# Edge counting interleaved with the query stage of a graph-transformer layer

## The edit

The counting has no block of its own any more. Each of the 10 token tiles of the query stage runs two of the 20 ranges on every engine: one before the transposes, one between the next queries and the output matmuls. The output of the query stage has one bank instead of two; the counting's small tiles lie in the space of an output weight that is no longer used. The fold's Wq and Wk are loaded during the query stage, into tiles that live on; its biases and bias rows, and then Wv, Wskip and Wlin, are loaded when the fold begins. In the last head of the attention, the store of group g's rows comes one group later in the queue, behind the next group's count loads.

```diff
...
-def stage_count(nc, edges, counts, fold_inputs):
+class Counting:
...
+    def __init__(self, b, edges, counts, free):
+        self.edges = edges
+        self.flat = counts.rearrange("n (s c) -> (n s) c", s=SIDES)
+        self.src_hot = b.sb("c_src_hot", [TOK, SETS, SUB, SIDE], BF16)
+        self.dst_hot = b.sb("c_dst_hot", [TOK, SETS, P, SUB], BF16)
+        self.zeros = free[0:TOK, 3, :].bitcast(BF16)[:, 0:512]
+        self.count_out = [free[:, i, :].bitcast(U16)[:, 0:SIDE] for i in range(2)]
+        self.apart = free[0:TOK, 2, :].bitcast(F16)[:, 0:SIDE]
+        self.acc = [b.ps(f"c_acc{i}", [P, 2, 512]) for i in range(2)]
...
+    def ranges(self, engine, block, between=lambda w: None):
+        bounds = [self.span(engine, 0)]
+        def window(w):
+            first, stop = bounds[0]
+            for ring in range(SETS):
+                block(w, first + SUB * ring, ring, ring == 0)
+            now, until = first + TURN, stop
+            if w + 1 < NW:
+                bounds[0] = self.span(engine, w + 1)
+            between(w)
+            with engine.Fori(now, until, TURN) as r:
                 for ring in range(SETS):
+                    block(w, r + SUB * ring, ring, False)
+        return window
+    def store(self, sp, w):
+        sp.wait_ge(self.copied, w + 1)
+        sp.dma_start(self.flat[P * w:P * (w + 1), :], self.count_out[w % 2][:, :]).then_inc(self.stored[w % 2], 16)
...
+        add_window = self.ranges(pe, add)
+        def window(w):
+            if w >= 2:
+                pe.wait_ge(self.copied, w - 1)
+            add_window(w)
+            for i, cols in enumerate(self.HALVES):
+                n = cols.stop - cols.start
+                ins = pe.matmul(acc[w % 2][:, i, 0:n], self.zeros[:, 0:P], self.zeros[:, 0:n], start=False, stop=True)
+            ins.then_inc(self.counted, 1)
+        return window
...
+        self.first_loaded = [nc.alloc_semaphore(f"f_first_loaded{i}") for i in range(2)]
+    def open(self, b):
         self.loaded = [b.sem(f"{k}_fold_loaded") for k in ("query", "value")]
+    def load_first(self, sp, gnn):
+        for i, name in enumerate(("Wq", "Wk")):
+            sp.dma_start(self.raw[i][:, :, :], gnn[name].rearrange("(c p) n -> p c n", p=P)[:, :, 0:D]
+                         ).then_inc(self.first_loaded[i], 16)
...
-        self.raw = [b.sb("f_query_raw", [P, DC, D]), b.sb("f_key_raw", [P, DC, D]), folded.raw[0], folded.raw[1]]
+        self.raw = [folded.raw[0], folded.raw[1], b.sb("f_value_raw", [P, DC, D]), b.sb("f_skip_raw", [P, DC, D])]
...
-        for w in range(4):
+        self.load_bias_row(sp, 0)
+        for w in (2, 3):
             self.load(sp, w, 0)
         self.load_lin(sp, 0)
-        self.load_bias_row(sp, 0)
...
+            inputs.load_first(sp)
...
+            sp.wait_ge(dots_done, HEADS)
...
+                if g >= 3:
+                    join.store_acc(sp, g - 3)
                 if g + 1 < NG:
                     join.load_base(sp, g + 1)
-                if g >= 2:
-                    join.store_acc(sp, g - 2)
+            join.store_acc(sp, NG - 3)
...
-        out_bank = [b.ps(f"m_out_bank{i}", [P, 512]) for i in range(2)]
+        out_bank = b.ps("m_out_bank", [P, 512])
+        counting = Counting(b, edges, counts, inputs.w_out_raw)
...
         @block.sync
         def _(sp):
-            for t in range(NT):
+            def store(t):
                 sp.wait_ge(out_copied, t + 1)
                 sp.dma_start(mixed[TOK * t:TOK * (t + 1), :], out_row[t % 2][:, :]).then_inc(stored[t % 2], 16)
+            folded.load_first(sp, gnn)
+            for t in range(NT):
+                if t:
+                    counting.store(sp, 2 * t - 1)
+                    store(t - 1)
+                counting.store(sp, 2 * t)
+            store(NT - 1)
+            counting.store(sp, NW - 1)
             for i in range(2):
                 sp.wait_ge(stored[i], 16 * NT // 2)
+                sp.wait_ge(counting.stored[i], 16 * NW // 2)
...
+            window = counting.on_scalar(act)
+            def exp(t):
+                act.wait_ge(centred, t + 1)
+                act.activation(query[t % 2][:, :], query[t % 2][:, :], ACT.Exp, scale=scale[:, t:t + 1]).then_inc(exp_done, 1)
             def out(t):
                 act.wait_ge(out_done, t + 1)
                 if t >= 2:
                     act.wait_ge(stored[t % 2], 16 * (t // 2))
                     act.wait_ge(counted, t - 1)
-                act.activation(out_row[t % 2][:, :], out_bank[t % 2][0:TOK, :], ACT.Copy).then_inc(out_copied, 1)
-
+                act.activation(out_row[t % 2][:, :], out_bank[0:TOK, :], ACT.Copy).then_inc(out_copied, 1)
+            exp(0)
             for t in range(NT):
-                act.wait_ge(centred, t + 1)
-                act.activation(query[t % 2][:, :], query[t % 2][:, :], ACT.Exp, scale=scale[:, t:t + 1]).then_inc(exp_done, 1)
+                window(2 * t)
+                if t:
+                    out(t - 1)
                 act.wait_ge(turned, t + 1)
                 act.activation(query_t[0][:, :, :].rearrange("p c n -> p (c n)"), turn_bank[:, 0:4 * TOK],
                                ACT.Copy).then_inc(turn_hi, 1)
-                if t:
-                    out(t - 1)
+                if t + 1 < NT:
+                    exp(t + 1)
+                window(2 * t + 1)
             out(NT - 1)
+            counting.take(act, NW - 1)
...
+            window = counting.on_vector(dve)
             centre(0)
             for t in range(NT):
                 dve.wait_ge(exp_done, t + 1)
@@ -2236,15 +2270,16 @@
                 link(dve.reciprocal(total[:, t % 2, :], total[:, t % 2, :]))
                 dve.tensor_tensor(heads(query[t % 2][:, :]), heads(query[t % 2][:, :]), spread(total[:, t % 2, :]),
                                   ALU.mult).then_inc(query_ready, 1)
+                window(2 * t)
                 if t + 1 < NT:
                     centre(t + 1)
                 dve.wait_ge(turn_hi, t + 1)
                 dve.tensor_tensor(query_t[1][:, :, :].rearrange("p c n -> p (c n)"), turn_bank[:, 0:4 * TOK],
                                   query_t[0][:, :, :].rearrange("p c n -> p (c n)").bitcast(F32),
                                   ALU.subtract).then_inc(turn_ready, 1)
-                if t >= 2:
-                    count(t - 2)
-            count(NT - 2)
+                window(2 * t + 1)
+                if t:
+                    count(t - 1)
             count(NT - 1)
...
-                if t >= 2:
-                    pe.wait_ge(out_copied, t - 1)
+                if t >= 1:
+                    pe.wait_ge(out_copied, t)
                 for f in range(DC):
                     for n, (x, y) in enumerate(PARTS):
-                        ins = pe.matmul(out_bank[t % 2][0:TOK, :], query_t[x][:, f, :], wt[1][y][:, f, :],
+                        ins = pe.matmul(out_bank[0:TOK, :], query_t[x][:, f, :], wt[1][y][:, f, :],
                                         start=(f == 0 and n == 0), stop=(f == DC - 1 and n == 2))
                 ins.then_inc(out_done, 1)
             queries(0)
             queries(1)
+            window = counting.on_tensor(pe)
             for t in range(NT):
+                window(2 * t)
                 pe.wait_ge(query_ready, t + 1)
                 for f in range(DC):
                     ins = pe.transpose(turn_bank[:, TOK * f:TOK * (f + 1)], query[t % 2][:, P * f:P * (f + 1)],
@@ -2288,6 +2325,7 @@
                 ins.then_inc(turned, 1)
                 if t + 2 < NT:
                     queries(t + 2)
+                window(2 * t + 1)
                 outs(t)
...
             with ExitStack() as weights:
                 fold_inputs = FoldInputs(Buffers(nc, weights), gnn, folded)
-                stage_count(nc, edges, counts, fold_inputs)
-                graph.close()
                 stage_fold(nc, fold_inputs, folded, ident, xnT, fold_bias, row_shift, value_bias, bias_dram, hidden)
...
```

More of the change, by code:

```diff
@@ L480, in _ @@
             turn(DC, len(units))
-def stage_count(nc, edges, counts, fold_inputs):
+class Counting:
     HALVES = (slice(0, 313), slice(313, SIDE))
[L487 to L515, removed]
-                for ring in range(SETS):
[L517 to L624, removed]
@@ new lines, in __init__ @@
+    def __init__(self, b, edges, counts, free):
[7 more added lines that the diff above has]
+        self.acc = [b.ps(f"c_acc{i}", [P, 2, 512]) for i in range(2)]
+        self.consts = b.sem("c_consts")
+        self.hot_ready = b.sem("c_hot_ready")
+        self.hot_used = b.sem("c_hot_used")
+        self.apart_ready = b.sem("c_apart_ready")
+        self.act_hot_ready = b.sem("c_act_hot_ready")
+        self.counted = b.sem("c_counted")
+        self.copied = b.sem("c_copied")
+        self.stored = [b.sem(f"c_stored{i}") for i in range(2)]
@@ new lines, in span @@
+    def span(self, engine, w):
```

(114 more changed lines are left out.)

## The computation

```python
edge_index = jnp.stack([src, dst])
xn = _layernorm(x, axis=-1)
x = x + _L0_gnn_ref(xn, edge_index, ...) + _L0_mix_ref(xn[None], ...)[0]
x = x + _L0_ffn_ref(_layernorm(x, axis=-1)[None], ...)[0]

# gnn: counts are used where the edges appear
alpha = jnp.einsum('ehc,ehc->eh', q[dst], k[src]) / np.sqrt(OUT_DIM)
ex = jnp.exp(alpha - amax[dst])
attn = ex / segment_sum(ex, dst)[dst]
agg = segment_sum(attn[:, :, None] * v[src], dst)

# mix: the query stage
q = jax.nn.softmax(q, axis=-1) * scale
out = jnp.einsum('bhde,bhnd->bhne', context, q)
out = jnp.einsum('bnf,cf->bnc', out.reshape(...), w_out)
```

## Where the time went without the edit

| | before |
|---|---|
| median of 3 runs | 1776.73 us (1775.28 to 1787.5) |
| profiled execution | 1785.29 us, span 1783.6 us |
| TensorE busy | 1602.9 us, 90% |
| VectorE busy | 1004.3 us, 56% |
| ScalarE busy | 579.4 us, 32% |
| mean granted TensorE clock | 0.952 |

### Its profile

How to read it: one execution, slowest core, us unless ns; L and a number is a source line. 1 busy time by engine, 2 the same in 40 slices (tenths; PEclk the granted TensorE clock), 3 DMA queues, 4 the chain that set the end, 5 groups by cost and what they waited for, 6 DMA issues and landing times. The chain is left out here.

```text
span 1783.6 us, 25498 instructions
## 1 busy us (share of the span) xinstructions
PE 1602.9 (90%) x8842; PEld 1329.7 (75%) x8842; DVE 1004.3 (56%) x2210; ACT 579.4 (32%) x1008; POOL 186.8 (10%) x182
## 2 busy tenths in 40 slices
PE   4899789889999799999999999999999872899994
PEld 3777544467776689987998889898888762788883
DVE  7236699965542455544454545445568665455553
ACT  3222377733330211222121222112233321455552
POOL 0800000000000344200000000000101002122221
PEclk9989899989999899999999999999999985899997
DMA  5600310044432433211111201111111118799996
GB/s 159 213 0 27 126 67 23 24 154 179 176 115 75 123 89 104 75 54 53 42 47 44 77 30 48 40 47 39 60 35 50 55 55 284 254 334 327 335 339 203
DMA packets 98955, 204.26 MB, mean 115 GB/s; under 512 B 5881, under 2 KB 8697, under 8 KB 97999
## 3 DMA queue, kind: packets, MB, share of 16 engines
q1 hardware_dynamic: 77238, 156.94, 26.0%
q0 software_dynamic: 8256, 19.89, 4.6%
q10 hardware_dynamic: 13399, 26.64, 4.3%
HBM read 150.22 MB, written 53.22 MB: 114 GB/s over the span
## 5 line engine op out<-in xcount | busy, mean ns | idle before, releaser
L1635 ACT ACTIVATE a_score<-a_score,a_shift 125x1254 f32<-125x1254 f32 x40 | 53.8, 1345 | 297.3 <-DVE a_shift L1729 297.3
L610 PE MATMUL c_acc<-c_src_hot,c_dst_hot 125*128 125x313 bf16 x756 | 128.6, 307 | 21.8 <-DVE c_src_hot L552 16.3
L2504 DVE TENSOR_TENSOR e_down_lo<-e_weights,e_down_hi 128x512 fp32r<-128x512 f32 x128 | 79.9, 686 | 82.6 <-ACT e_down_hi L2451 82.6
L610 PEld LDWEIGHTS c_acc<-c_src_hot,c_dst_hot 125*128 125x128 bf16 x756 | 62.2, 106 | 85.3 <-DVE c_src_hot L552 60.0
L2568 PEld LDWEIGHTS e_mid_bank<-e_rows_t,e_weights 128*128 128x128 f32 x1024 | 121.5, 195 | 3.7 <-ACT e_rows_t L2434 0.2
L2568 PE MATMUL e_mid_bank<-e_rows_t,e_weights 128*128 128x98 f32 x1024 | 121.1, 278 | 0.0
L1833 PE MATMUL a_bank_c<-xnT_hi,a_query_w_hi 128*128 (+1 forms) x320 | 94.8, 296 | 10.9 <-DVE a_query_w_lo L1695 10.9
L552 DVE TENSOR_SCALAR c_src_hot<-g_side_no,g_col 125x625 bf16<-125x625 f16 x315 | 103.4, 380 | 0.0
L1833 PE MATMUL a_bank_c<-xnT_lo,a_query_w_hi 128*128 (+1 forms) x320 | 92.6, 289 | 0.0
L1833 PE MATMUL a_bank_c<-xnT_hi,a_query_w_lo 128*128 (+1 forms) x320 | 92.4, 289 | 0.0
L1874 PE MATMUL a_bank_a<-a_value_hi,a_prob_t_hi 125*125 125x512 f32 x200 | 81.2, 406 | 0.0
(11 more groups left out here) (409 smaller groups left out, 3960.3 us busy)
## 6 DMA issues: line engine op xcount, KB each, us to landing
e_weights<-in_L_ffn_W SPq DMA_DIRECT2D x64, 1024.0 KB, 13.8
a_count<-counts_dram SPq DMA_DIRECT2D x40, 305.2 KB
a_hold<-hidden_dram ACTq DMA_DIRECT2D x18, 500.0 KB
hidden_dram<-a_hold ACTq DMA_DIRECT2D x15, 500.0 KB
slots_in_dram<-m_zero_rows SPq DMA_DIRECT2D x1, 6296.5 KB
e_rows<-slots_in_dram SPq DMA_DIRECT2D x32, 196.8 KB
f_query_raw<-in_L_gnn_Wq SPq DMA_DIRECT2D x4, 1024.0 KB
f_key_raw<-in_L_gnn_Wk SPq DMA_DIRECT2D x4, 1024.0 KB, 7.7
```

The source lines that it names most:

```text
L610: ins = pe.matmul(acc[w % 2][:, i, 0:cols.stop - cols.start], dst_hot[:, ring, :, k], src_hot[:, ring, k, cols], start=opens and k == 0, s ...
L1635: act.activation(score[t][:, :], score[t][:, :], ACT.Exp, bias=shift[:, t:t + 1], scale=SCALE).then_inc(exp_done, 1)
L2504: ins = dve.tensor_tensor(down_t[k % 2][1][:, c, :], down[k][:, c, :], down_t[k % 2][0][:, c, :].bitcast(F32), ALU.subtract)
```

## A guess before measuring

It took TensorE to bound the query stage and VectorE the counting, one after the other; 1776.7 - 20 + 3 - 11 = 1749 us, rounded to 1748, with 1730 to 1766 us in 8 of 10 cases.

## On the chip

Change in run time: -1.4%.

| | before | changed |
|---|---|---|
| median | 1780.14 us (1775.28 to 1787.5, 4 runs) | 1755.64 us (1749.52 to 1759.23, 4 runs) |
| ratio | | 0.9863, 95% interval 0.9827 to 0.9899 |
| profiled execution, span | 1785.29 us, 1783.6 us | 1749.52 us, 1747.8 us |
| mean granted TensorE clock | 0.952 | 0.963 |

The kernel is 24.5 us faster. The two profiled executions differ by more, 35.8 us of span, because the one of before is among the slower runs of its kernel and the changed one is the fastest of its own. So the difference has to be cut at fixed points of the work. (A mask is VectorE's marking of the places without an edge, once for each tile of 125 rows; the shift matmul is the fold's last step.)

What follows compares the result with a forecast made beforehand.

Steps and rivals of the forecast that it cites:

- The overlap of counting and query stage: Query stage and counting, 138 to 358 us: interleaving them takes 200 us instead of 220, 20 us gained.
- a stall of about 1 us on each of 10 tiles: Interleaved query stage and counting: about 1 us lost per tile, giving 200 us beside TensorE's 191 us of work.
- The fold's entry: Start of the fold: late 8 KB bias and bias rows, with Wv, Wskip and Wlin behind Wq and Wk, cost 3 us.
- The count loads behind the row stores: Last attention head: VectorE waits 14.8 us for queued count loads; with loads ahead of stores about 11 us goes.
- The way to a slower kernel: Each of 20 ranges leaves a 2 us emptied pipe, 40 us, and the fold waits 10 us: 1796 us; slower, chance 0.05.

## Review

### Why the prediction was right, and where its terms were off

**The cause.** The kernel became 24.5 us faster (1780.14 to 1755.64 us), and the larger part, 16 us, is the order of one queue in the last head: with that order alone put into the old kernel it took 1761.15 us, 0.990 of before, and the last head's groups took 161.5 us instead of 177.5. By medians that order alone is 19.0 us, and the rest of the change 5.5 us with overlapping intervals, so what the rest is worth is read from stretches of the traces and not from the times. The interleaving, which is nearly all of the diff, is worth 11.6 to 13.2 us up to the fold's start (212.5 us against 224.1 and 225.7), of which 5.4 to 7.1 us are overlap and 4.5 to 6.1 us the block boundary that disappeared; the fold gives 3.9 us back. -13.2 + 3.9 - 15.9 = -25.2 us.

**The forecast** was 1748 us from a sum of -20, +3 and -11 us, that is -28 us, from a base of 1776.7 us. Measured against it are -13.2, +3.9 and -15.9: the first term was too large by 7, the third too small by 5, and that these errors nearly cancel is luck. Of the 7.6 us between forecast and measurement about 3 are the terms', and 3.4 are the base, which four runs put at 1780.14 us. The range of 1730 to 1766 us held the time.

**The overlap of counting and query stage, sized at 20 us.** The forecast took TensorE's 191 us and VectorE's 182 us of work, laid one over the other, added a stall of about 1 us on each of 10 tiles, and came to 200 us for the pair. The pair's stretch fell from 219.9 to 203.9 us, but only half of that is the mechanism it described; the other half is the boundary, below. The stall was sized too small: TensorE was idle 17.9 us in the pair, 1.8 us per tile, beside 186.0 us of work. VectorE's waits come to the same: 9.4 us over the 10 tiles for ScalarE to copy the high part of the turned softmax rows, 0.9 us per tile, and another 8.5 us for TensorE to free a set of one-hots. And 2.7 us of the stretch that ended at the last copy of counts are no gain: the query stage's statistics and square root now stand behind the last range, where they lengthen the way to the fold from 5.8 to 8.6 us. Both could be read from the code: a chain of transpose, copy and low part in each tile costs VectorE what TensorE and ScalarE take for it, and a tail that follows the loop follows whatever is put into the loop.

**What was not in the argument at all: the boundary.** With the 20 ranges of the counting behind the loop over the token tiles, in the same block but not interleaved, the way from the first query matmul to the fold took 219.6 us, against 224.1 and 225.7 with a block of their own and 212.5 interleaved. TensorE's idle time before the first count matmul was 7.89 us with the boundary and 2.04 without, and the granted clock of the 17 us behind it 0.84 and 1.00; in the 5.5 us at half clock it made 21 matmuls against 30. The forecast subtracted a sum of busy times from a stretch "with the barrier between them" and so counted the boundary's end as part of the overlap; without it, the overlap it described brought 5.4 to 7.1 us.

**The fold's entry, charged at 3 us.** The size was right (3.9 us), the place half wrong. It was laid on the 8 KB biases as well as on the bias rows; the 8 KB landed while VectorE was still in a memset of 1.76 us, and cost at most 0.2 us. All of it is one wait of 3.97 us for a bias row. The entry itself also grew by 2.8 us, which the forecast did not have: that is the uncovered tail, for it stayed at 8.5 us (5.8 before) when all bias loads came early. With the bias loads issued during the query stage the fold went from 192.6 back to 188.4 us and the kernel from 1755.64 to 1750.84 us (intervals of the two ratios overlap), while the three late 1 MB loads stayed where they were and hid under the turns of Wq and Wk, as forecast.

**The count loads behind the row stores, sized at 11 us.** The wait was read rightly (14.8 us in two pieces) and discounted wrongly: part of it was expected to fall on something else. The last head lost 15.9 us, more than the wait. In the changed kernel TensorE is busy 160.6 of 161.6 us there; before, it idled over 6 us behind each wait, and around the end of the first idle time the granted clock was 0.5 for 6.8 us (1399.9 to 1406.7 us), 5.7 of them under matmuls. From the third group's second mask to the fourth's it took 45.7 us before and 39.0 changed, and from there to the fifth's 48.2 and 38.9: 6.7 and 9.3 us lost to waits of 7.3 and 7.5 us, the second with the half-clock matmuls in front of it. That this clock loss follows the wait is shown only by its going with it: it is in the one trace with the old order and in none of four with the new one.

**The way to a slower kernel** supposed that every range would begin with an emptied pipe of 2 us. It did not: VectorE fills the two sets while TensorE is in the query and output matmuls, and the idle time in the whole pair is 26.8 us for VectorE and 17.9 us for TensorE, ends included.

### What to carry to other kernels

A wait of an engine for a load that stands behind a store in the same queue was worth its whole length here, where TensorE follows that engine, and it is repaired by the order of two lines; look for it before merging stages. When two stages are merged, price three things apart: the overlap, the boundary that goes (idle time and the half clock behind it), and the tail that is now uncovered. A load that moves to a stage's entry costs only where its first reader is reached before it lands: here 4 us for a bias row, at most 0.2 us for 8 KB and nothing for 3 MB.

### What the runs showed of the hardware

- Two count loads of 305 KB, issued 0.3 us after a 500 KB store, beside another 500 KB load and four scatters on other queues, took 13.9 us from issue to their reader; 48 us later, again 0.3 us after a store, they took 14.2 us. The Trainium skill, page "DMA: Bandwidth & Descriptors", section "Issuing engines are not separate DMA queues", says that transfers of all issuing engines run on the same 16 DMA engines and interleave. The trace agrees with that as far as it goes; which of the three neighbours cost how much was not tried.
- In 7.89 us of idle time between two blocks TensorE's granted clock fell to 0.5, the lower of its two levels (1.2 of 2.4 GHz), and stayed there for 10.2 us: 4.9 us idle and 5.4 us of matmuls. With the store order alone it was 10.2 us again; around 2.04 us of idle time it did not fall. In the 5.5 us of matmuls at the lower level there were 21, at the upper level 30.
- The length of a stretch at half clock is no measure of its cost: around the fold's start it lasted 17.1 us before, 23.9 us changed and 20.5 us with the biases early, with TensorE busy for 12.2, 13.0 and 12.4 us of it, and the fold took 188.7, 192.6 and 188.4 us; the 4 us between them are a wait for a load.
- With the 16 DMA engines full (share 1.05) for 11.5 us, the counting made 69 matmuls at full clock, against 65 in the same time with the DMA engines nearly idle (0.06).
